# Eight weighted one-hot matrices built in pairs within steps 1 to 4 of a message-passing loop instead of ahead of the loop

## What was changed

`weigh_overflow` builds the two matrices of one graph per call instead of all eight, and is called in steps 1 to 4 of the loop, right behind `pick`, instead of once at the end of `mix`. The semaphore `over_weighed` then rises by 4 per group, and TensorE's wait ahead of the aggregate of the packed step is adapted to that. `GB` is 4, `NB` is 2 and `UNITS` is 8.

```diff
--- before.py
+++ after.py
@@ -1258,9 +1258,9 @@
                 v.tensor_copy(over_index[:, 0:UNITS], over_sel[:, :, 0]).then_inc(sem["over_selected"], 1)
                 v.tensor_scalar(over_value[:], over_sel[:, :, 1], fits[:, 0:1], None, ALU.mult)
 
-            def weigh_overflow():
-
-                for u in range(UNITS):
+            def weigh_overflow(b):
+
+                for u in range(b * NB, (b + 1) * NB):
                     ins = v.tensor_scalar(over_weight[:, u], every_node[:], over_node[:, u:u + 1], over_value[:, u:u + 1],
                                           ALU.is_equal, ALU.mult)
                 ins.then_inc(sem["over_weighed"], 1)
@@ -1374,6 +1374,8 @@
                             variances(step, 0)
                             dve.wait_ge(sem["gathered"], (gathers + step) * 2 + 2)
                             pick(g, step + 2)
+                            if 1 <= step <= GB:
+                                weigh_overflow(step - 1)
                     variances(step, 1)
 
                 for step in range(LEAST):
@@ -1777,7 +1779,6 @@
                     store_output(3)
                 if l1:
                     pick(a, 1)
-                    weigh_overflow()
 
             def centre_weights():
 
@@ -1911,7 +1912,7 @@
                     for half_ in halves:
                         pe.wait_ge(sem["msg_ready"], (done + step) * 2 + half_ + 1)
                         if step == OVER_AT:
-                            pe.wait_ge(sem["over_weighed"], g + 1)
+                            pe.wait_ge(sem["over_weighed"], (g + 1) * GB)
                             aggregate_overflow(half_).then_inc(sem["summed"], 1)
                             continue
                         if step < STEPS - 1:
```

## The computation

```python
h = jnp.maximum(_layernorm(x, axis=-1), 0.0)
x = x + _L2_gnn_ref(h, adj, ...)

def _L2_gnn_ref(node_features, adjacency, W1, b1, g1, be1, W2, b2, g2, be2):
    m_j = jnp.einsum('bnd,do->bno', node_features, W1[:D])
    m_i = jnp.einsum('bnd,do->bno', node_features, W1[D:])
    pre = m_j[:, None, :, :] + m_i[:, :, None, :] + b1
    msg = jax.nn.gelu(_layernorm(pre, g1, be1), approximate=False)
    agg = jnp.einsum('bijo,bij->bio', msg, adjacency)
    upd_in = jnp.concatenate([node_features, agg], axis=-1)
    updated = _layernorm(upd_in @ W2 + b2, g2, be2)
    return updated
```

## The kernel as it stood

| | before |
|---|---|
| median of 3 runs | 510.76 us (509.87 to 514.14) |
| profiled execution, its own time | 511.3 us |
| its span, slowest core (core 3) | 509.6 us |
| spans of the 8 cores | 503.0 to 509.6 us |
| TensorE matmul busy | 376.8 us (74%) |
| VectorE busy | 379.6 us (74%) |
| ScalarE busy | 273.4 us (54%) |
| GpSimd busy | 237.9 us (47%) |
| chain that ended last | VectorE 41%, TensorE 36%, issue 6%, ScalarE 4% |
| granted TensorE clock, mean of a core | 0.831 to 0.854 |

### Profiler output for the unedited kernel

One profiled execution on the slowest core, in us unless ns is written; L12 is line 12 of the kernel. 1 busy time (PEld: TensorE's weight loads), 2 busy tenths in 40 slices (PEclk: granted clock), 3 DMA queues, 4 the chain that ended last, 5 costly groups with the idle time before them and its releaser, 6 DMA issues.

```text
span 509.6 us, 8817 instructions; the slowest of 8 cores (503.0 to 509.6 us)
## 1 busy us (share of the span) xinstructions
PE 376.8 (74%) x2883; PEld 326.8 (64%) x2883; DVE 379.6 (74%) x1236; ACT 273.4 (54%) x731; POOL 237.9 (47%) x217
## 2 busy tenths in 40 slices
PE   1614664499377999858376598799789997589997
PEld 1504323388255898754155497699678987479996
DVE  1378899998999977778999999972899764942111
ACT  4632876565255746359465643213567546666431
POOL 6013054432548987324648535124199753582210
PEclk9965556677688999976787799959989999589999
DMA  5483000010003210000000000010421100000001
GB/s 130 108 223 102 2 1 1 0 48 1 1 12 94 62 45 26 5 2 1 0 1 0 2 0 1 3 46 20 158 73 59 48 6 2 1 2 1 0 1 43
DMA packets 21456, 16.97 MB, mean 33 GB/s; under 512 B 4048, under 2 KB 18000, under 8 KB 21392
## 3 DMA queue, kind: packets, MB, share of 16 engines
q1 hardware_dynamic: 21392, 16.21, 11.6%
HBM read 15.02 MB, written 1.18 MB: 32 GB/s over the span
## 4 chain that ended last, share of the span: by engine, by line
DVE 41%; PE 36%; issue 6%; ACT 4%; DVEq 4%; SPq 3%; DMA 2%; PEld 1%; POOL 1%; PEldq 0%; ACTq 0%
DVE n_bank_a L1341 4%; PE n_bank_d L1886 4%; DVE v_top_at L1277 3%; PE n_bank_d L2057 3%; PE n_bank_d L2058 3%; PE n_bank_d L2059 3%; PE n_bank_b L1863 3%; DVE v_adj L1284 2%; PE n_bank_b L2175 2%; PE n_bank_c L1863 2%; DVE v_top L1271 2%; DVE v_diff L1544 2%; DVE v_onehot L1322 2%; PE n_bank_c L2059 2%; PE n_bank_c L2057 2%
## 5 line engine op out<-in xcount | busy, mean ns | idle before, releaser
L539 POOL TENSOR_TENSOR v_prstd<-v_pvar,all_neg_half 128x4 f32<-128x4 f32 x44 | 47.5, 1080 | 29.8 <-DVE v_pvar L1337 26.7
L612 POOL TENSOR_TENSOR v_sd_low<-v_sd_whole,v_sd 128x512 fp32r<-128x512 f32 x16 | 22.4, 1402 | 48.6 <-ACT v_sd L791 48.6
L1721 DVE TENSOR_TENSOR v_sd_low<-v_sd_whole,v_sd 128x512 fp32r<-128x512 f32 x16 | 13.5, 846 | 39.1 <-ACT v_sd L791 39.1
L2057 PE MATMUL n_bank_c<-all_l_w,v_fT 128*128 128x256 f32 x112 | 40.0, 357 | 0.0
L1886 PE MATMUL n_bank_d<-v_diag,v_msg 128*128 128x128 f32 x320 | 39.9, 278 | 0.0
L790 ACT ACTIVATE v_sd_whole<-n_bank_c 128x512 f32<-128x512 f32 x32 | 19.1, 598 | 36.9 <-PE n_bank_c L2059 36.4
L531 POOL TENSOR_TENSOR v_diag<-v_value,all_ident 128x512 f32<-128x512 f32 x36 | 37.6, 1046 | 1.9 <-PE n_bank_d L1886 1.9
L1886 PEld LDWEIGHTS n_bank_d<-v_diag,v_msg 128*128 128x128 f32 x320 | 37.4, 192 | 0.1
L612 POOL TENSOR_TENSOR v_fT_low<-v_fT_whole,v_fT 128x256 fp32r<-128x256 f32 (+1 forms) x26 | 21.6, 833 | 29.8 <-ACT v_fT L799 29.6
L851 ACT ACTIVATE v_msg<-n_bank_a 128x512 f32<-128x512 f32 x44 | 24.4, 588 | 19.1 <-PEq L1945 10.0
L2059 PE MATMUL n_bank_c<-all_l_w,v_fT_low 128*128 128x256 f32 x112 | 33.1, 295 | 0.0
(11 more groups left out here) (368 smaller groups left out, 1354.1 us busy)
## 6 DMA issues: line engine op xcount, KB each, us to landing
v_spread<-slot_rows SPq DMA_DIRECT2D x24, 256.0 KB, 3.2
v_adj<-in_adj SPq DMA_DIRECT2D x8, 256.0 KB, 5.9
v_adj_l<-in_adj SPq DMA_DIRECT2D x8, 256.0 KB, 3.6
v_ring<-in_x SPq DMA_DIRECT2D x2, 512.0 KB, 6.2
out_x<-v_xout SPq DMA_DIRECT2D x8, 128.0 KB, 1.9
v_wu<-in_L_gnn_wu SPq DMA_DIRECT2D x4, 192.0 KB, 2.8
v_spread<-over_rows SPq DMA_DIRECT2D x2, 256.0 KB, 3.1
all_W<-in_L_gnn_W SPq DMA_DIRECT2D x2, 128.0 KB, 6.9
```

Of the source, the lines that this page charges most:

```text
L539: nc.gpsimd.tensor_tensor(prstd[:, step % 2, some], pvar[:, some], minus_half[:, some], ALU.pow).then_inc(sem["prstd_ready"], 1)
L612: return nc.gpsimd.tensor_tensor(low, whole, high, ALU.subtract)
L2057: nc.tensor.matmul(acc, weights[0], moving[0], start=start, stop=False, skip_group_check=True)
```

## A guess before measuring

The prediction took a VectorE-ScalarE chain of about 4.4 us a step as the loop's limit, with TensorE's gathers partly binding in steps 2 and 3. 2 x 2.1 - 1 = +3.2 us on 510.8 gave 514.0 us, range 508.8 to 517.2.

## On the chip

New time over old: 1.0082, so slower.

| | before | changed |
|---|---|---|
| median, 8 runs each | 511.16 us (509.87 to 514.14) | 515.86 us (513.09 to 522.52) |
| ratio | | 1.0082, 95% interval 1.0053 to 1.0111 |
| span of the slowest core | 509.6 us | 513.5 us |
| mean span of the 8 cores | 506.0 us | 511.3 us |
| VectorE busy | 379.6 us | 378.7 us |

The account below looks back on a forecast made before the run.

Parts of the forecast that it names:

- the sum: Whole kernel: 2 x 2.1 us cost in the loop less 1 us won at the head, +3.2 us, giving 514.0 us.
- 0.67 + 0.4 + 0.4 + 0.67 = 2.1 us per group: Steps 1 to 4: the inserted pairs add 0.67 us where the VectorE-ScalarE chain rules, 0.4 us in steps 2 and 3.
- The reason given for the smaller cost of steps 2 and 3: Steps 2 and 3: TensorE's gathers bind for part of the time, so 0.4 us is counted there.
- The reason given, that the pairs stand between two links of the chain: Steady loop: new operations stand between the one-hot matrix and the four normalising operations, adding 0.67 us where this chain rules.
- The head: Before the slot loop: removing 2.67 us of VectorE operations per group wins nothing in group 0, about 1 us in group 1.
- later steps have no spare time to win the cost back: Loop after steps 1 to 4: the 2.1 us per group added there is not won back.

## Review

### Why the prediction was right, and the half of the cost that it left out

The forecast was 514.0 us for 510.76 us before, +3.2 us, within 1%, with a range of 508.8 to 517.2 us. The measured times were 515.86 us against 511.16 us, ratio 1.0082 (1.0053 to 1.0111): within 1%, slower, inside the range. A second measurement of the changed kernel, four runs, gave 518.38 us against 511.94 us, ratio 1.0124 (1.0060 to 1.0188), which is over 1% and above the top of the range. That the first one fell within 1% is in part luck: the sum left out 2.5 us, as shown below.

Two words for what follows. A pass is one run of the loop over one group on one core; a trace has 16 (8 cores, 2 groups), and there are two traces each of the kernel before and of the changed one. Steps 1 to 4 are timed on VectorE from the first normalising instruction of step 1 to that of step 5, and the head from the last `v_own` operation ahead of the loop to the first normalising instruction.

**The main cause.** A pair of operations, 0.65 us together, was put into a chain of VectorE and ScalarE that already sets the pace of each step. VectorE had no room for it: in the kernel before it idles 0.12 us in a step of 4.42 us. With the change, steps 1 to 4 take 19.69 us in place of 17.53 us per group at full clock. The same eight operations put into steps 7 and 8, where VectorE waits for TensorE, left the steps at 17.53 us, and the whole kernel then took 510.52 us against 511.58 us before, ratio 0.9967 (0.9940 to 0.9995). With the operations moved to steps 3 to 6 at the same place within the step, the cost moved with them (19.85 us in place of 17.68 us for those four steps). Over two groups the longer steps 1 to 4 make 4.3 us at full clock, and operations held up, low clock and waits in them 2.5 us more; the shorter head and the shorter step behind give back 1.1 us.

**The step "0.67 + 0.4 + 0.4 + 0.67 = 2.1 us per group", what the pairs would cost in steps 1 to 4, was right in its sum, at full clock.** Measured: 19.69 - 17.53 = 2.16 us, and the step behind is 0.14 us shorter. The shares were different: the first step pays the whole pair (4.27 to 4.91 us), the other three 0.51 us each (4.42 to 4.93). In the changed kernel the chain can be added up: normalisation of the first half 1.14, variance 0.07, one-hot 0.79, pair 0.65, normalisation of the second half 1.05, then 1.24 us through ScalarE's copy and message back to VectorE, together 4.94 us. Without the pair it would be 4.29 us, near the 4.27 us that the first step of before shows. The other steps of before have 4.42 us, for there the variance operation in this chain is held up behind GpSimd's `v_diag`, and in the changed kernel it is not. The kernel before on core 3 and the changed one on core 2, the link between the first normalisation and the one-hot matrix in their chains, and its row in the timelines:

```profile
170.36 0.21 DVE v_pvar L1337
...
169.50 1.05 POOL L531 TENSOR_TENSOR v_diag<-v_value,all_ident 128x512 f32<-128x512 f32 x1
170.27 0.30 DVE L1337 TENSOR_SCALAR v_pvar<-v_pstats 128x4 f32<-128x4 f32 x1
```

```profile
171.20 0.07 DVE v_pvar L1337
...
169.93 1.05 POOL L531 TENSOR_TENSOR v_diag<-v_value,all_ident 128x512 f32<-128x512 f32 x1
171.10 0.16 DVE L1337 TENSOR_SCALAR v_pvar<-v_pstats 128x4 f32<-128x4 f32 x1
```

That gives back about 0.15 us of the pair's 0.65. The reason given for the smaller cost of steps 2 and 3, that TensorE's gathers bind there for part of the time, was wrong: on passes of the kernel before at full clock VectorE waits for TensorE in none of steps 1 to 4.

**The reason given, that the pairs stand between two links of the chain, was only part of it.** With the pairs at the end of the step, outside that place, steps 1 to 4 still took 18.84 us, 0.85 us less than with the change and 1.31 us more than before, and VectorE had no idle time left. Two limits lie close together, the chain and VectorE's own load: whoever takes the pair off the first meets the second.

**The head was read rightly.** Nothing was won in group 0, as forecast: there VectorE reaches the one-hot matrix of slot 2 earlier and waits 2.00 us for its row, where it waited 0.26 us before. In group 1 about 1 us was expected, as TensorE's next gather would soon be the limit, and the head is 0.84 us shorter (6.36 to 5.52 us); VectorE waits 1.03 us for that gather. With all eight operations put back ahead of the loop and the pairs kept in the steps, the head of group 1 was 6.36 us again. The 2.67 us of operations were worth 0.84 us in one group out of two.

**At full clock the sum is the forecast:** 2 x 2.16 - 2 x 0.14 - 0.84 = +3.2 us.

**The step that was left out:** the sum closed with the remark that later steps have no spare time to win the cost back, and held only costs at full clock; nothing in it stood for operations of the pairs held up by GpSimd, for low clock, or for new waits for a slot's row. Over two traces of each kernel, steps 1 to 4 take 21.20 us on average in the changed kernel, 1.51 us over the pass at full clock, and 17.79 us before, 0.26 us over it. For two groups that is 2 x (1.51 - 0.26) = 2.5 us more. With it the sum is 5.7 us, and the mean span of the cores grew by 5.3 us (506.6 to 511.9 us). The 2.5 us have two parts.

The first, about 1.6 us, comes in passes at low clock. 20 of 32 passes of the changed kernel are over 1 us longer than at full clock, 3 of 32 before. Step 2 of group 1 on core 2 of the changed kernel, all engines:

```profile
377.11 0.88 DVE L1322 TENSOR_SCALAR v_onehot<-v_spread,v_node_of 128x1024 f16<-128x1024 bf16 x2 [0.16 <-PE n_bank_b L1864]
...
377.91 1.46 DVE L1264 TENSOR_SCALAR v_over_weight<-v_every_node,v_over_node,v_over_value 128x256 f32<-128x256 f32 x2
378.00 1.22 POOL L531 TENSOR_TENSOR v_diag<-v_value,all_ident 128x512 f32<-128x512 f32 x1
...
378.79 1.89 PE L1864 MATMUL n_bank_c<-v_parts,v_onehot 128*128 128x128 f16 x16 [1.18 <-ACT n_bank_c L805]
```

The gather takes 1.89 us in place of 1.07 us at a granted clock of 0.50, the 1.2 GHz level. The gather ahead of it, at the same clock and also 1.89 us long, makes the one-hot matrix wait 0.16 us, and the pair behind it comes under GpSimd's `v_diag`: it takes 1.46 us in place of 0.73 us, since one of the two operations takes 1.14 us and not 0.40. The step lasts 5.92 us. So it goes in all 20 long passes: step 2 takes 5.87 to 5.92 us in place of 4.93, and one operation of its pair is held up. With the pairs at the end of the step or in steps 3 to 6 no operation of a pair took over 0.41 us. In the kernel before, two neighbouring steps at low clock take 5.66 and 4.51 us; the changed kernel's steps 2 and 3 take 5.92 us and up to 6.01 us. How much of that difference is the held operation, and how much a longer stretch of low clock, was not separated.

The Trainium skill, page "SBUF — State Buffer", section "Who interferes with whom", says that a `tensor_scalar` of VectorE in a mode that uses two ports and a GpSimd instruction take a shared pair of ports as a lock: the second to issue blocks until the first is done. The trace agrees: GpSimd's operation ends at 378.00 + 1.22 = 379.22 us, the pair at 377.91 + 1.46 = 379.37 us.

What TensorE did in step 1, in windows (us, then busy time of PE, PEld, DVE, ACT, POOL, then the granted clock): first a pass of the changed kernel on core 7, then one of the kernel before on core 1, both at full clock:

```profile
155.70:160.60 4.90, 2.40 (x28) 1.66 (x29) 4.38 (x18) 2.48 (x10) 3.86 (x5) 1.00 0.32 112
```

```profile
152.30:156.60 4.30, 2.41 (x29) 1.67 (x30) 4.18 (x16) 2.37 (x9) 3.44 (x4) 1.00 0.35 117
```

And on core 2 of the changed kernel in group 1, the stretch before the clock fell and the one at low clock:

```profile
368.30:374.80 6.50, 2.41 (x31) 1.63 (x28) 4.99 (x17) 1.91 (x10) 2.38 (x4) 1.00 0.48 84
374.80:381.60 6.80, 5.38 (x40) 3.96 (x40) 5.76 (x18) 4.12 (x15) 5.10 (x6) 0.50 0.46 73
```

Step 1 has little work for TensorE, since no messages are aggregated yet: 2.4 us. Before it does this in 4.30 us, with the pair in 4.90 us, and with the wait for the row of slot 3 in over 6 us. The Trainium skill, page "TensorE: Matmul & The Clock Gate", section "What's actually happening", says that the gate's ratio follows how busy the array has lately been; these windows go that way. The other runs do so only in part. Low clock within steps 1 to 4 came to 58 us over 32 passes before and to 174 us in the changed kernel; over 16 passes it came to 85 us with the pairs at the changed place and the head as before, and to 20 us with the pairs in steps 3 to 6. But with the pairs at the end of the step it came to 10 us over 16 passes, less than before, though the first steps take 4.71 us there against 4.27 and 4.42 us. So the longer steps alone are not shown to bring the low clock. What is shown is that low clock and long passes grow in number with the pairs right behind the one-hot matrix in the first steps; why, and why a given core falls and its neighbour, with the same step times up to there, doesn't, stays open.

The second part, about 0.9 us, is the first step of group 1: 6.05 us on average in the changed kernel, and 4.91 us when nothing is in the way. On 11 of 16 passes VectorE waits there 0.20 to 1.51 us for the row of slot 3; before it was 2 of 16, and with the head put back 0 of 8. The queue issues this transfer 3.2 us after the head's start in all kernels, so a shorter head only meets it sooner. Over all 16 passes the waits are 0.52 us on average, 0.08 us before, which is half of the 0.9 us. The other half goes with operations that come late by such a wait and are then held up: on 12 of the 16 passes the one-hot matrix or the pair of step 1 runs longer. Neither a wait for the row nor the low clock is needed for it. The same step on core 0 in the second trace of the changed kernel, VectorE and GpSimd, and the window around it (granted clock 1.00):

```profile
370.98 0.91 DVE L1322 TENSOR_SCALAR v_onehot<-v_spread,v_node_of 128x1024 f16<-128x1024 bf16 x2
...
371.81 1.46 DVE L1264 TENSOR_SCALAR v_over_weight<-v_every_node,v_over_node,v_over_value 128x256 f32<-128x256 f32 x2
371.99 1.12 POOL L531 TENSOR_TENSOR v_diag<-v_value,all_ident 128x512 f32<-128x512 f32 x1
```

```profile
369.70:375.00 5.30, 2.06 (x23) 1.15 (x20) 5.26 (x17) 2.29 (x11) 2.64 (x3) 1.00 0.37 114
```

The one-hot matrix starts 0.13 us later behind the variance operation than on a pass with undisturbed steps, GpSimd's `v_prstd` then takes 1.01 us and not 1.39, `v_diag` starts ahead of the pair's second operation, and the step lasts 5.81 us in place of 4.91. So the pairs stand not only in the chain but also right ahead of `v_diag`, where a shift of 0.13 us went with 0.9 us more for the step. That the row of slot 3 is waited for on more cores in some kernels than in others with the same head (5 of 8 with the matrices in steps 7 and 8, 2 of 8 with the pairs in steps 3 to 6, 1 of 8 with the pairs at the end of the step) wasn't explained.

### What to carry to other kernels

Eight small operations cost by where they stand: 2.67 us of VectorE time ahead of the loop were worth 0.84 us in one of two groups, cost over 2 us a group in the loop's busiest steps, and nothing in two steps where VectorE waits for TensorE. Ask of each step of a loop which engine waits in it, add up the chain with the new work in it, and put the work where the row after it still shows idle time. A sum made of undisturbed steps is a lower bound: the pairs stood just ahead of a GpSimd operation that can hold them up, and 20 of 32 passes, those where a gather at low clock or a late row had shifted them by a little, were over 1 us longer. So look also at what runs on GpSimd right behind the place, and read all passes of a trace.

### What the hardware showed beyond that

- VectorE's 128x256 `tensor_scalar`, 0.40 us alone, took about 1.14 us, once 1.25 us, when GpSimd's `v_diag` was already running, and a 128x4 variance operation 0.55 us in place of 0.16 us. The other way round, GpSimd's 128x4 `v_prstd` took 1.39 us in place of 1.01 us in steps where VectorE's one-hot and weighted matrices came right on it.
- Two passes with the same instructions can differ by over 3 us in steps 1 to 4 (19.70 us on core 6 and 23.21 us on core 7 of the changed kernel, group 1, behind heads of 5.54 us each), by a wait for one row and by the operations held up and the low clock that come with it. A single core's trace is no measure of such a change; the 16 passes of a trace are.
